# The last part of a fused attention and routed-FFN block: compact context rows, bias matmuls in bf16, router scores by VectorE products

## The edit

The context is stored without its gaps: four stores of 16 rows for each group in place of one of 128 rows, so that an entry is loaded as two tiles of 128 rows in place of four, and projected by half the matmuls. Both biases are split into three bf16 rows during the setup and added by one bf16 matmul for each PSUM bank. ScalarE now applies the norm's scale and shift, VectorE multiplies by `cb` and adds `sb` in two halves and then makes each token's score as a product with `w_router` summed along the row. TensorE spreads the eight score columns into the row of all scores by eight transposes; the matmuls and turns that made the scores, and the diagonal pick on VectorE that gave the score columns back, are gone.

```diff
@@ -63,7 +63,7 @@
         k=t("k_parts", [3, B * NG * DK, HB * S], BF16),
         c=t("c_parts", [5, B * NG * HB, S], BF16),
         v=t("v_by_block", [NB, P, B * NG * DK * HB]),
-        ctx=t("ctx", [B * NG, P, S]),
+        ctx=t("ctx_rows", [B * NG, HB * DK, S]),
         relv=t("relv_ext", [XW + P, DK]),
         sorted=t("h_by_rank", [TOPK, D]),
         ffn_sum=t("ffn_sum_by_rank", [TOPK, D]),
...
@@ -789,9 +789,11 @@
                 sp.dma_start(rrow[:], rr[:]).then_inc(rrow_in, 16)
                 sp.wait_ge(ctxn_ok, NC)
                 sp.sem_inc(ctxn_ok, -NC)
-                sp.dma_start(dr["ctx"][bass.ds(g, 1)].rearrange("o p t -> (o p) t"), ctxs[:]).then_inc(ctx_out, 16)
-                sp.wait_ge(ctx_out, 16)
-                sp.sem_inc(ctx_out, -16)
+                for h in range(HB):
+                    sp.dma_start(dr["ctx"][bass.ds(g, 1), h * DK:(h + 1) * DK].rearrange("o p t -> (o p) t"),
+                                 ctxs[32 * h:32 * h + DK, :]).then_inc(ctx_out, 16)
+                sp.wait_ge(ctx_out, 16 * HB)
+                sp.sem_inc(ctx_out, -16 * HB)
 
             def step(g, i, first, left):
                 if not first:
...
@@ -1212,33 +1214,37 @@
 def setup_ffn(nc, io, w):
 
     with ExitStack() as ctx:
-        wop = ctx.enter_context(nc.sbuf_tensor("wop", [P, KT, H, 32], F32))
-        pt = [ctx.enter_context(nc.psum_tensor(f"wo_t{i}", [P, CH], F32)) for i in range(2)]
+        wo = ctx.enter_context(nc.sbuf_tensor("wo", [P, KT, D], F32))
+        brow = ctx.enter_context(nc.sbuf_tensor("brow", [1, 2, D], F32))
+        bsplit = ctx.enter_context(nc.sbuf_tensor("bsplit", [1, 3, 2, 2, D], BF16))
+        pt = ctx.enter_context(nc.psum_tensor("wo_t", [P, CH], F32))
         loaded, const_step = ctx.enter_context(nc.semaphore("ffn_in")), ctx.enter_context(nc.semaphore("ffn_const"))
-        wo_zero, turned = ctx.enter_context(nc.semaphore("wo_zero")), ctx.enter_context(nc.semaphore("wo_turned"))
+        split, packed = ctx.enter_context(nc.semaphore("bias_split")), ctx.enter_context(nc.semaphore("bias_packed"))
+        turned, dve = ctx.enter_context(nc.semaphore("wo_turned")), ctx.enter_context(nc.semaphore("bias_step"))
         blk = ctx.enter_context(nc.Block())
-        N_WO = 2 * KT
+        N_LOADS = 7
 
         @blk.sync
         def _(sp):
-            sp.wait_ge(wo_zero, 1)
-            for t in range(KT):
-                sp.dma_start(wop[:, t, :, 0:DK], io["Wo"][t * P:(t + 1) * P, :].rearrange("p (h d) -> p h d", d=DK)
-                             ).then_inc(loaded, 16)
-                sp.dma_start(wop[:, t, 0, DK:DK + 1], io["b_o"][t * P:(t + 1) * P].rearrange("(p o) -> p o", o=1),
-                             allow_slow_non_contiguous=True).then_inc(loaded, 16)
+            sp.dma_start(wo[:], io["Wo"].rearrange("(t p) k -> p t k", p=P)).then_inc(loaded, 16)
+            sp.dma_start(brow[:, 0], io["b_o"].rearrange("(o d) -> o d", o=1)).then_inc(loaded, 16)
+            sp.dma_start(brow[:, 1], io["b2"].rearrange("(o d) -> o d", o=1)).then_inc(loaded, 16)
             sp.dma_start(w["w1"][:], io["W1"].rearrange("(t p) f -> p t f", p=P)).then_inc(loaded, 16)
             sp.dma_start(w["w2"][:], io["W2"].rearrange("(t p) f -> p t f", p=P)).then_inc(loaded, 16)
             sp.dma_start(w["b1c"][:], io["b1"].rearrange("(t p) -> p t", p=P), allow_slow_non_contiguous=True
                          ).then_inc(loaded, 16)
-            sp.dma_start(w["b2_row"][:], io["b2"].rearrange("(o d) -> o d", o=1)).then_inc(loaded, 16)
-            sp.dma_start(w["wr"][:], io["w_router"].rearrange("(t p) -> p t", p=P), allow_slow_non_contiguous=True
+            sp.dma_start(w["wr_bc"][:], io["w_router"].rearrange("(o d) -> o d", o=1).broadcast_to([P, D])
                          ).then_inc(loaded, 16)
+            sp.wait_ge(split, 1)
+            for n in range(3):
+                sp.dma_start(w["bias"][n:n + 1].rearrange("o b k d -> o (b k d)"),
+                             bsplit[:, n].rearrange("o b k d -> o (b k d)")).then_inc(packed, 16)
+            sp.wait_ge(packed, 16 * 3)
 
         @blk.gpsimd
         def _(pool):
             pool.memset(w["mhalf2"][:], -0.5).then_inc(const_step, 1)
-            pool.memset(w["one_row"][:], 1.0).then_inc(const_step, 1)
+            pool.memset(w["ones3"][:], 1.0).then_inc(const_step, 1)
             pool.memset(w["before"][:], 1.0).then_inc(const_step, 1)
             pool.wait_ge(const_step, 3)
 
...
@@ -1247,21 +1253,32 @@
 
         @blk.tensor
         def _(pe):
-            pe.wait_ge(loaded, 16 * (N_WO + 5))
-            for hg in range(NG):
+            pe.wait_ge(loaded, 16 * N_LOADS)
+            for kt in range(KT):
                 for t in range(KT):
-                    mm = pe.transpose(pt[hg // 2][:, hg % 2 * D + t * P:hg % 2 * D + (t + 1) * P],
-                                      wop[:, t, hg * HB:(hg + 1) * HB].rearrange("p h c -> p (h c)"), w["ident"][:])
+                    mm = pe.transpose(pt[:, kt * D + t * P:kt * D + (t + 1) * P], wo[:, t, kt * P:(kt + 1) * P],
+                                      w["ident"][:])
             mm.then_inc(turned, 1)
 
         @blk.vector
         def _(v):
-            v.memset(wop[:], 0.0).then_inc(wo_zero, 1)
+            steps = 0
+
+            def done(ins):
+                nonlocal steps
+                steps += 1
+                ins.then_inc(dve, 1)
+                v.wait_ge(dve, steps)
+
+            v.wait_ge(loaded, 16 * N_LOADS)
+            for n in range(3):
+                for k in range(2):
+                    done(v.tensor_copy(bsplit[:, n, :, k], brow[:]))
+                if n < 2:
+                    done(v.tensor_tensor(brow[:], brow[:], bsplit[:, n, :, 0], ALU.subtract))
+            v.sem_inc(split, 1)
             v.wait_ge(turned, 1)
-            for k in range(2):
-                v.tensor_copy(w["woT"][:, 2 * k:2 * k + 2], pt[k][:, :].rearrange("p (g n) -> p g n", g=2))
-            for kt in range(KT):
-                v.tensor_copy(w["wr_bc"][:, kt], w["wr"][:, kt:kt + 1].broadcast_to([P, P]))
+            done(v.tensor_copy(w["woT"][:], pt[:, :].rearrange("p (g n) -> p g n", g=KT)))
 
 
 def ffn(nc, io, dr, out, w, nbatch=B):
...
@@ -1355,7 +1370,7 @@
         def _(sp):
             def load(b):
                 sp.dma_start(xin[:], io["x"][bass.ds(b, 1)].rearrange("o (t p) d -> p (o t) d", p=P)).then_inc(x_in2, 16)
-                sp.dma_start(cin[:], dr["ctx"][bass.ds(b * NG, NG)].rearrange("g p t -> p g t")).then_inc(c_in, 16)
+                sp.dma_start(cin[:], dr["ctx"][bass.ds(b * NG, NG)].rearrange("(k g) r t -> (g r) k t", g=2)).then_inc(c_in, 16)
 
             def load_rows(b, i):
                 sp.dma_start(mrow[:, i].rearrange("p f d -> p (f d)"),
...
@@ -1397,32 +1412,24 @@
                 pe.wait_ge(sbc_pe, NC)
                 pe.sem_inc(sbc_pe, -NC)
                 for f in range(NF):
+                    pe.matmul(bank[PROJ[f]][:, :], w["ones3"][:], w["bias"][:, 0].rearrange("o k d -> o (k d)"),
+                              start=True, stop=False, skip_group_check=True)
                     for k in range(2):
                         at = (2 * f + k) * P
-                        for hg in range(NG):
-                            mm = pe.matmul(bank[PROJ[f]][:, k * D:(k + 1) * D], cin[:, hg, at:at + P],
-                                           w["woT"][:, hg], start=(hg == 0), stop=(hg == NG - 1))
+                        for kt in range(KT):
+                            mm = pe.matmul(bank[PROJ[f]][:, k * D:(k + 1) * D], cin[:, kt, at:at + P],
+                                           w["woT"][:, kt], start=False, stop=(kt == KT - 1), skip_group_check=True)
                     mm.then_inc(proj_full, 1)
 
-            def turn_and_score(b2):
-                pe.wait_ge(h2_ok, 1)
-                pe.sem_inc(h2_ok, -1)
+            def spread_scores():
+                pe.wait_ge(scol_pe, 1)
+                pe.sem_inc(scol_pe, -1)
                 pe.wait_ge(proj_free, NF)
                 pe.sem_inc(proj_free, -NF)
-                for n in range(NT_H):
-                    kt, half = n % KT, n // KT
-                    if n >= 2:
-                        pe.wait_ge(hT_ok, n - 1)
+                for c in range(NC):
                     for t in range(4):
-                        mm = pe.transpose(bank[TURN[n % 2]][:, t * P:(t + 1) * P],
-                                          h2[:, b2, 4 * half + t, kt * P:(kt + 1) * P], w["ident"][:])
-                    mm.then_inc(turn_full, 1)
-                pe.wait_ge(hT_ok, NT_H)
-                pe.sem_inc(hT_ok, -NT_H)
-                for c in range(NC):
-                    for kt in range(KT):
-                        mm = pe.matmul(bank[SCORE[c]][:, :], w["wr_bc"][:, kt], hT[:, kt, c * CH:(c + 1) * CH],
-                                       start=(kt == 0), stop=(kt == KT - 1))
```

(77 more changed lines are left out.)

## The program it belongs to

```python
# x: [16, 1024, 256]; mod = silu(c) @ wmod gives sa, ca, ga, sb, cb, gb for each batch entry
h = layernorm(x) * (1 + ca) + sa
x = x + ga * attention(h)          # 16 heads of 16, relative keys and values, out = ctx @ Wo.T + b_o
h = layernorm(x) * (1 + cb) + sb
x = x + gb * ffn(h)

def ffn(h):                         # S = 1024 tokens, k = 512 of them are routed
    scores = einsum('bsd,d->bs', h, w_router)
    top_scores, top_idx = top_k(scores, k)
    selected = take_along_axis(h, top_idx)
    processed = gelu(selected @ W1 + b1) @ W2 + b2      # 256 -> 1024 -> 256
    return h.at[top_idx].add(sigmoid(top_scores) * processed)
```

## Baseline

| what | us |
|---|---|
| median of 3 runs (7388.72 to 7407.48) | 7397.64 |
| the profiled execution, its own time | 7398.99 |
| its span | 7397.3 |
| PE busy in the span | 6691.2 |
| first and last start of the projection matmuls (L1403) | 6282.3, 7240.4 |
| those matmuls, busy, 16 entries together | 227.3 |
| bias matmuls of down (L1454), busy, 16 entries together | 44.4 |
| turns of h (L1417) and score matmuls (L1424), busy | 36.4 and 60.9 |
| PE waiting for hs (L1430), 6500 to 7100 us, 9 times | 62.5 in all, 8.6 the longest |
| PE busy, DVE busy, POOL busy in 6700 to 6900 us (200 us) | 168.0, 137.3, 99.7 |

### Its profile

The page is one execution under the profiler, slowest core; times in us unless marked ns, Lnnn a source line. Parts: engine busy times, 40 slices in busy tenths (PEclk is TensorE's granted clock), DMA queues, the critical chain, the costliest instruction groups (busy, mean ns, idle before and its releaser), DMA issues. The chain is left out here.

```text
span 7397.3 us, 191515 instructions
## 1 busy us (share of the span) xinstructions
PE 6691.2 (90%) x81264; PEld 3741.7 (51%) x81264; DVE 4497.2 (61%) x9581; ACT 3628.1 (49%) x6515; POOL 1317.3 (18%) x1282
## 2 busy tenths in 40 slices
PE   5776999999999999999999999999999997788886
PEld 2443455555555555555555555555555553555554
DVE  4554666666666566666666666656666663666674
ACT  2333465556565555665555665655656654111111
POOL 2332010011011011111100110101101100345444
PEclk8887899999999999999999999999999998899998
DMA  3444011211111121111121111121111111233332
GB/s 107 146 145 123 15 28 31 35 30 31 29 29 29 34 34 31 30 29 29 28 38 30 31 28 29 29 37 31 31 29 28 29 30 52 73 118 120 117 116 66
DMA packets 281546, 380.05 MB, mean 51 GB/s; under 512 B 131821, under 2 KB 216654, under 8 KB 267858
## 3 DMA queue, kind: packets, MB, share of 16 engines
q1 hardware_dynamic: 268370, 342.24, 20.3%
q0 software_dynamic: 12288, 25.21, 1.3%
HBM read 227.13 MB, written 145.35 MB: 50 GB/s over the span
## 5 line engine op out<-in xcount | busy, mean ns | idle before, releaser
L1100 DVE TENSOR_REDUCE tmax<-pp 128x1 f32<-128x512 f32 x4096 | 2769.7, 687 | 922.2 <-PE pp L860 892.6
L1066 ACT ACTIVATE prob<-pp 128x512 f32<-128x512 f32 x4096 | 2364.7, 602 | 962.3 <-DVE pp L1146 849.0
L870 PE MATMUL pp<-qpk,kpk 98*128 98x512 bf16 (+7 forms) x5632 | 1619.9, 333 | 62.6 <-PEq L963 50.0
L860 PE MATMUL pp<-kpk,qpk 96*128 96x512 bf16 (+7 forms) x5632 | 1605.6, 330 | 11.8 <-DVE tmax L1100 6.2
L1146 DVE TENSOR_TENSOR pp<-pp,dt 128x160 f32<-128x160 f32 (+2 forms) x2560 | 802.5, 314 | 943.8 <-PE pp L870 926.1
L883 PE MATMUL pp<-prob,vs 128*17 128x256 f32 (+1 forms) x18432 | 1289.7, 366 | 25.6 <-PEq L997 24.9
L1190 POOL COPY dt<-prob 128x768 f32<-128x768 f32 (+2 forms) x640 | 433.4, 677 | 4900.9 <-PE pp L883 4900.9
L834 PE MATMUL pp<-qpk,rkp 96*128 96x28 bf16 (+1 forms) x12288 | 806.0, 232 | 62.3 <-PEq L822 49.7
L870 PEld LDWEIGHTS pp<-qpk,kpk 98*128 98x128 bf16 (+1 forms) x5632 | 453.3, 100 | 799.5 <-ACT prob L1066 403.6
L834 PEld LDWEIGHTS pp<-qpk,rkp 96*128 96x128 bf16 x12288 | 691.9, 114 | 287.4 <-issue 247.0
L860 PE MATMUL pp<-identb,dh 128*32 128x32 bf16 (+1 forms) x5632 | 803.7, 202 | 0.0
(11 more groups left out here) (153 smaller groups left out, 5841.9 us busy)
## 6 DMA issues: line engine op xcount, KB each, us to landing
qpk<-q_parts SPq DMA_DIRECT2D x384, 128.0 KB
kpk<-k_parts SPq DMA_DIRECT2D x384, 128.0 KB
xin<-in_L_attn_x_dram SPq DMA_DIRECT2D x32, 1024.0 KB, 5.7
ctx<-ctxs SPq DMA_DIRECT2D x64, 512.0 KB, 2.6
cin<-ctx SPq DMA_DIRECT2D x16, 2048.0 KB, 10.9
q_parts<-part SPq DMA_DIRECT2D x96, 256.0 KB, 2.2
k_parts<-part SPq DMA_DIRECT2D x96, 256.0 KB, 2.3
v_by_block<-vout SPq DMA_DIRECT2D x128, 128.0 KB, 1.7
```

The lines of the kernel that those rows point to most:

```text
L860: mm = pe.matmul(o, l, r, start=(n == 0), stop=(n == len(mms) - 1), skip_group_check=True)
L870: mm = pe.matmul(out[:, lo - c * CH:hi - c * CH], kpk[0:rows, b3, at:at + P], qpk[0:rows, b3, h * S + lo:h * S + hi], start=(n == 0), stop ...
L1066: act.activation(prob[:, q % RING * HB + t % HB], bank(ST_BANKS[t % 3]), ACT.Exp, scale=SCALE).then_inc(exp_ok, 1)
L1100: v.tensor_reduce(tmax[:, t // NC, t % NC:t % NC + 1], bank(S_BANKS[t % 2]), AX, ALU.max).then_inc(s_free, 1)
```

## Timing with the edit

The edit hardly moved the run time (+0.45%).

| | median us | range, runs |
|---|---|---|
| before | 7397.64 | 7388.72 to 7407.48, 5 |
| changed | 7429.79 | 7427.13 to 7435.98, 5 |

The ratio is 1.0045, with a 95% interval of 1.0030 to 1.0059: 32 us slower between the medians. The profiled execution of the changed kernel took 7427.13 us, with a span of 7425.4.

A forecast was written before the change was run, and what follows sets the result against it. The prediction took a loop through several engines to bound the last part: 15 periods growing about 3 us (45 us), about 10 given back by first and last entries, some 3 for setup, +38 us in all: 7436 us, range 7385 to 7480.

The forecast's parts named there:

- A loop through several engines sets the pace, not TensorE: Last part: scores, ranks, scatter, load, up, scores form the loop, with a period of 65.4 us; PE waits within it.
- The forecast rival: Last part: PE's own work sets the period, about 13 us leave each of 16 entries, time near 7230 us; chance 0.1 for faster by over 0.3%.
- Behind the last gelu 13.3 us pass instead of 7.6: From the last gelu's start to the next pick or count: 13.3 us in place of 7.6, 5.7 more.
- The gelu: First term behind the last gelu's start: 0.7 us for that gelu, before ScalarE's norm.
- Four norm operations: ScalarE's norm behind the gelus: about 1.3 us for four norms.
- The multiply, add and products: After the norm, both halves: 4.6 us of multiply and add, eight score products of some 0.45; with settling 8.8 us.
- The spreading and its copies: Last term before the next count: spread and two copies take 2.5 us.
- The pick's removal brings 5.2 us less 2.5 for products held back: On the loop before the first count: diagonal pick removed, 5.2 us, less 2.5 for GpSimd's residual slowing count operations; 2.7 gained.
- A period grows by 3 us, 45 us in all: Last part's loop: each period about 3 us longer, over 15 periods 45 us.
- The first and last entries give back about 10: First and last entries, whose chain passes project and down: about 10 us saved.
- The setup costs 3 us more: Setup: splitting the biases costs some 3 us.
- The sum is +38 us: Whole kernel: all terms together make it 38 us slower, 7436 us; chance 0.7 for slower by over 0.3%.

## Afterwards

### Why the prediction was right

The kernel became 32 us slower because of where the router scores' work now stands. ScalarE makes the norm behind the eight gelus of the upper FFN, and VectorE's multiply, add and score products wait for it, though the norm could start 17.0 us earlier (its shift is complete at 6748.9 us, its first operation starts at 6765.9). With the norm put before the first gelu and nothing else changed, the kernel took 7302.0 us and the period of the loop fell from 68.3 to 59.5 us; with the norm put back on VectorE it took 7296.4. Both are some 95 us below the kernel before (ratios 0.9872 and 0.9869).

Point by point:

- *A loop through several engines sets the pace, not TensorE.* Right. The compact context and the bias matmuls alone, which take 130 us (6691.2 to 6561.5) of TensorE's busy time out of the kernel, gained 29 us. In the loop that work brought little: a period fell by 1.6 us, and the pick was 1.45 us shorter, held back less by GpSimd's residual. In the profiled execution another 12 us came from the first and last entries. The forecast rival, a time near 7230 us if TensorE's work set the period, did not come. Its figures do not fit together either: 13 us in each of 16 entries would give some 7190 us, and TensorE's busy time fell by 147 us in the whole change, 9.2 in each entry, in part because a record of the projection's matmuls took 473 ns in place of 383.
- *Behind the last gelu 13.3 us pass instead of 7.6.* The timeline has 13.8. Three terms were off, by 0.8 and 0.7 us one way and by 0.9 the other. The gelu took 0.6 us to the norm's start, not 0.7. Four norm operations were put at 1.3 us and ready after 2.1 (6765.87 to 6767.96). The multiply, add and products were put at 8.8 us and took 7.9 (6767.96 to 6775.84). The spreading and its copies took 3.2 us from there, not 2.5: TensorE had idled for 11 us, the granted clock was 0.77 from 6700 to 6900 us, and the eight transposes took 1.94 us, where they take 1.04 right behind up.
- *The pick's removal brings 5.2 us less 2.5 for products held back.* Right in mechanism and near in size. The kernel before spent 22.2 us from pick to scatter, the changed one 18.4, which is 3.8 gained in the period read, not 2.7. Over all periods the gain was about 3.0: the pick and its sum took 5.0 us on the mean, and the count's products grew by 2.0. The products of the count lost 3.0 us per period against the same kernel without GpSimd's residual, but those of before had been held back too (479 ns on the mean against 348, 1.0 us), so the rise is 2.0 us, not 2.5. The loop's other stretches were the same: 12.1 us of scatter, 6.9 us from the load to the matmuls; up took 0.3 us more.
- *A period grows by 3 us, 45 us in all.* It grew by 3.4 us on the mean, 51 in all.
- *The first and last entries give back about 10.* They gave back 12.3: 10.5 before the first load of hs and 1.8 behind the last.
- *The setup costs 3 us more.* This term was too large: from the start of the last context store to the first load of x there are 21.2 us (6241.2 to 6262.4), where there were 20.6 (6250.5 to 6271.1), so 0.6 us more. From there to the first projection matmul it is 9.1 us and was 11.2, as the context load is half as large; that gain was not in the sum.
- Not forecast: the attention part's last store began 9.3 us earlier in the profiled execution. In five kernels that have the same attention part and the same four stores, the changed one among them, that start lies between 6241.2 and 6259.1 us, and the kernel before has 6250.5. So the 9.3 us lie within the spread, and nothing here gives them to the change.
- *The sum is +38 us.* Without those 9.3 us the profiled executions differ by 37.4 us. That it comes so near is partly luck: the periods cost 6.2 us more than forecast, and the ends and the setup 6.8 us less (12.3 in place of 10 given back, 1.5 less in place of 3 more up to the first projection).

The two parts of the change work against each other. The compact part alone has a ratio of 0.9965, the whole 1.0045, so that norm and scores as they stand cost a factor of 1.0080, some 59 us. With the norm ahead of the gelus the whole has 0.9872, and the same norm and scores gain a factor of 0.9907, some 69 us.

The Trainium skill, page "SBUF — State Buffer", section "Who interferes with whom", says that a VectorE instruction with two SBUF inputs contends with a GpSimd instruction that reads SBUF, and that one with at most one SBUF input, outside the two-port modes, does not. The traces agree on both: without the residual the two-input products of the changed kernel fell from 726 to 348 ns on the mean, while the one-input counts of 896 elements take 1146 ns on the mean in both kernels.

### What to carry to other kernels

Before work is moved to an engine with time to spare, look at what stands ahead of it in that engine's program order: 4 us of norm on an engine that is mostly idle in this part cost 8.8 us in each period because of the queue that they stood in, not their length. Find the loop that closes from one period to the next and sum its stretches; work taken out beside it moves little, as here the 130 us of TensorE's that brought 29. And where two engines hold each other back, the gain of a faster step elsewhere depends on what it shifts their operations against: beside the same residual the pick took from 1.5 to 5.3 us, and two products of the count took 8.2 us together, where they take 0.7 without it.

### What the runs showed of the hardware

- GpSimd's 128x2048 fp32 additions and products, 4.5 us each, hold back VectorE's operations with two inputs in SBUF until their end: a product of 128 columns takes 0.34 us alone and up to 5.20 us beside them (with the norm on VectorE). It goes the other way too: in the kernel before the addition took 5.40 us in place of 4.5 where the pick was at work when it started.
- The granted clock of TensorE was 0.78 on the mean from 6500 to 6700 us in the changed kernel and 0.91 in the kernel before. The changed kernel's TensorE waits 8.4 and 11.1 us in a period. Eight 128x128 fp32 transposes took 1.94 us behind such a wait, and 1.04 us where up's matmuls ran until then.
- With the context load at 1024 KB in place of 2048, the store issued behind it on the same queue landed after 7.8 us and not 9.2.
